# One block for the q, k, v projection and the attention, with the first group's maxima between projection matmuls

### Which function is being tuned?

```python
x = x + 0.5 * lora_ffn(layernorm(x))                 # x: (2, 1024, 512), float32
x = x + sparse_linear(layernorm(x))
x = x + 0.5 * lora_ffn(layernorm(x))
x = x + 0.5 * bin_ffn(layernorm(x))                  # weight = wscale * sign(w) + wbias
# attention on layernorm(x): 32 heads of 16, causal, rotary
q, k, v = (y @ wq, y @ wk, y @ wv)                   # y = layernorm(x)
q, k = rotary(q), rotary(k)
scores = where(causal, q @ k.T / 4, -max)
x = x + (softmax(scores) @ v) @ wo
x = x + 0.5 * bin_ffn(layernorm(x))
```

### What does the change do?

`project_qkv` and `attention` become one function and one block, with every tile at a fixed address of one memory map and the loops written out. The weights of the last layer are parked in DRAM after they are made and read back during attention, so that there is room. PSUM is divided so that the ring has banks of its own in the last four slots. The 48 units of group 0 are issued between the projection matmuls of slots 12 to 15, and the rows of group 0 are loaded after slot 7 is stored.

```diff
-            project_qkv(nc, g)
-        attention(nc, g)
+            qkv_and_attention(nc, g)
...
+            sp.dma_start(g.bin_parts[0], g.w_hi[BIN_FFN][:].bitcast(F32)).then_inc(s_spilled, 16)
+            sp.dma_start(g.bin_parts[1], g.w_lo[BIN_FFN][:].bitcast(F32)).then_inc(s_spilled, 16)
...
+        OPEN = TILES - SUPER
+        OPENING = {OPEN: range(0, 12), OPEN + 1: range(12, 26), OPEN + 2: range(26, 40), OPEN + 3: range(40, NU)}
...
# SyncE
+            for N in range(SLOTS):
+                store(N)
+            all_stored(SLOTS)
+            load(0)
+            for N in range(SLOTS, OPEN):
+                store(N)
+            sp.wait_ge(pair_ready, OPEN)
+            load(1)
+            for N in range(OPEN, LAST):
+                store(N)
+            sp.wait_ge(ring_done, NU + 1)
+            load_max(0)
+            sp.wait_ge(pair_ready, TILES)
+            load(2)
+            store(LAST)
+            sp.wait_ge(products, TILES)
+            sp.dma_start(wo[:], g.wo_in).then_inc(wo_loaded, 16)
...
+                if G == 1:
+                    all_stored(TILES)
+                    sp.dma_start(g.w_hi[BIN_FFN][:].bitcast(F32), g.bin_parts[0]).then_inc(bin_loaded, 16)
+                    sp.dma_start(g.w_lo[BIN_FFN][:].bitcast(F32), g.bin_parts[1]).then_inc(bin_loaded, 16)
...
# TensorE
-            for n, u in enumerate(UNITS):
-                max_unit(u, 0, n, ring[n % NBANK], 0)
-            turn_max(0, NU, ring[NU % NBANK], 1)
+            for N in range(TILES):
+                if N + SUPER < TILES:
+                    turn(N + SUPER)
+                units = list(OPENING.get(N, ()))
+                first = 3 * KC if N == OPEN else 8
+                for m, _ in enumerate(itertools.chain(project_v(N), project_pair(N))):
+                    if units and m >= first and (m - first) % 2 == 0:
+                        n = units.pop(0)
...
+                        max_unit(UNITS[n], 0, n, ring[n % NBANK], 0)
+                    if N == LAST and m == 9 * KC - 2:
+                        pe.wait_ge(ready, 1)
+                        turn_max(0, NU, ring[NU % NBANK], 1)
...
# ScalarE, in attend(G)
+                    if G == 0 and n == 12:
+                        high_and_middle(LAST)
+                    if 1 <= G <= KC and n == 20:
...
+                        nc.scalar.copy(g.w_hi[OUT_PROJ][:, G - 1, :], wo[:, G - 1, :]).then_inc(wo_hi_ready, 1)
-            nc.scalar.copy(g.w_hi[OUT_PROJ][:], wo).then_inc(wo_hi_ready, 1)
...
# VectorE, in slot N
+                for n in units[:6]:
+                    maximum(UNITS[n], 0, n, ring[n % NBANK])
+                if N:
+                    rest_of(N - 1)
+                for n in units[6:]:
+                    maximum(UNITS[n], 0, n, ring[n % NBANK])
+                if N == LAST:
+                    for k in range(4):
+                        negate_step(k, 0, NU)
+                    take_turned(0, NU, ring[NU % NBANK])
+                multiply(N)
```

More of the change, by code:

```diff
@@ L1248, with qkv_and_attention @@
 NEG = -3.0e38
-def attention(nc, g):
+def qkv_and_attention(nc, g):
+    SUPER = 4
+    TOK = SUPER * P
+    HALF = S // P // SUPER
+    AHEAD = SUPER + 2
+    SLOTS = SUPER * HALF
+    PAIRS = [("q", 0), ("q", 1), ("k", 0), ("k", 1)]
+    STORES = 6 * 16
+    LAST = TILES - 1
     NBUF = 3
@@ L1275, in attention @@
-        ident_b = sb("ident_b", [P, P], BF16)
-        causal = sb("causal", [P, P], BF16)
-        behind = sb("behind", [P, D])
-        scores = [ctx.enter_context(nc.psum_tensor(f"att_scores{i}", [P, D], F32)) for i in range(NBANK)]
-        ring = [ctx.enter_context(nc.psum_tensor(f"att_ring{i}", [P, D], F32)) for i in range(NBANK)]
-        o_bank = [ctx.enter_context(nc.psum_tensor(f"att_o{i}", [P, D], F32)) for i in range(2)]
-        ready, wo_loaded, wo_hi_ready, wo_split = (sem(n) for n in ("constants", "wo_loaded", "wo_hi_ready", "wo_split"))
+        w_hi, w_lo = g.qkv_hi, g.qkv_lo
@@ new lines, in qkv_and_attention @@
+        xt_hi = [at(f"xt_hi{u}", 48 + 16 * u, [P, KC, TOK], F32R) for u in range(HALF)]
+        xt_lo = [at(f"xt_lo{u}", 56 + 16 * u, [P, KC, TOK], F32R) for u in range(HALF)]
+        cos = at("cos", 80, [P, S])
+        sin = at("sin", 84, [P, S])
+        xn = [at(f"xn{p}", 88 + 2 * p, [P, D]) for p in range(2)]
+        prod = [at(f"prod{p}", 92 + 8 * p, [P, 4, TOK]) for p in range(2)]
+        parts = [at(f"parts{p}", 108 + 6 * p, [P, 2, 3, TOK], BF16) for p in range(2)]
+        ROWS_AT = (120, 48, 0)
@@ new lines, in qkv_and_attention @@
+        q_rows = [at(f"q_rows{i}", ROWS_AT[i], [P, GH, S], BF16) for i in range(NBUF)]
+        k_rows = [at(f"k_rows{i}", ROWS_AT[i] + 8, [P, GH, S], BF16) for i in range(NBUF)]
+        probs = [at(f"probs{i}", 16 + 16 * i, [P, GH, S]) for i in range(2)]
+        v_rows = [at(f"v_rows{i}", 64 + 4 * i, [P, QT, GH, 32]) for i in range(NBUF)]
+        o_t = at("o_t", 76, [P, S])
+        wo = at("wo", 80, [P, KC, D])
+        g.w_hi[OUT_PROJ], g.w_lo[OUT_PROJ] = at("w_hi_out", 88, [P, KC, D], F32R), at("w_lo_out", 96, [P, KC, D], F32R)
@@ new lines, in qkv_and_attention @@
+        causal = at("causal", 139.5, [P, P], BF16)
+        inv_sum = at("inv_sum", 139.75, [P, 2, QT // 2 * GH])
+        stats = [at(f"stats{i}", 140 + i / 32, [P, 6]) for i in range(4)]
+        mean_var = [at(f"mean_var{i}", 140.125 + i / 32, [P, 2]) for i in range(4)]
+        var_eps = [at(f"var_eps{p}", 140.25 + p / 32, [P, 1]) for p in range(2)]
+        rstd = [at(f"rstd{p}", 140.3125 + p / 32, [P, 1]) for p in range(2)]
+        neg_half = at("neg_half", 140.375, [P, 1])
+        eps = at("eps", 140.40625, [P, 1])
@@ new lines, in qkv_and_attention @@
+        bank = [ctx.enter_context(nc.psum_tensor(f"att_bank{i}", [P, D], F32)) for i in range(8)]
+        xt_bank = [bank[p][:].rearrange("p (c n) -> p c n", c=KC) for p in range(2)]
+        pair_bank = [[bank[4 + 2 * p + e] for e in range(2)] for p in range(2)]
+        ring, scores, o_bank = bank[0:3], bank[4:7], [bank[3], bank[7]]
+        tables_loaded = sem("tables")
+        mv_ready, rstd_ready, xn_ready, xt_ready, hi_ready, lo_ready, v_projected, v_copied = (sem(n) for n in (
+            "mv_ready", "rstd_ready", "xn_ready", "xt_ready", "hi_ready", "lo_ready", "v_projected", "v_copied"))
@@ L1283, in attention @@
+        pair_ready, products, rotated, high, rest, middle, low = (sem(n) for n in (
+            "pair_ready", "products", "rotated", "high", "rest", "middle", "low"))
+        stored = [sem(f"stored{p}") for p in range(2)]
+        ready, wo_loaded, wo_hi_ready, bin_loaded = (sem(n) for n in ("constants", "wo_loaded", "wo_hi_ready", "bin_loaded"))
         rows_loaded = [sem(f"rows_loaded{i}") for i in range(NBUF)]
@@ L1326, in ring_plan @@
                 plan += [("max", u, 1) for u in UNITS[0 if is_first(G) else HU:]]
-                after_next = UNITS[:HU] if not isinstance(G, int) or G + 2 <= last else []
+                after_next = UNITS[:HU] if G + 2 <= last else []
                 plan += [("max", u, 2) for u in after_next[:TURN_LATE]] + [("turn",)]
@@ L1405, in woven @@
             return out
-        def turns(eng, turn):
-            for G in range(GROUPS):
-                turn(G, G % NBUF, G // NBUF)
         def is_last(G):
-            return isinstance(G, int) and G == GROUPS - 1
+            return G == GROUPS - 1
         def is_first(G):
-            return isinstance(G, int) and G == 0
+            return G == 0
         def after(buf, cycle):
@@ new lines, in _, with store @@
+            sp.dma_start(sin[:], g.sin_in).then_inc(tables_loaded, 16)
+            def store(N):
+                b, n = divmod(N, SLOTS)
+                p, u, (which, half) = N % 2, n // SUPER, PAIRS[n % SUPER]
+                sp.wait_ge(low, N + 1)
+                rows = g.scratch[which].rearrange("c (h e f) t -> e c h f t", e=2, f=8)
+                for e in range(2):
+                    for c in range(3):
+                        dst = rows[e, c, half * 16:(half + 1) * 16, :, b * S + u * TOK:b * S + (u + 1) * TOK]
+                        sp.dma_start(dst, parts[p][:, e, c, :]).then_inc(stored[p], 16)
@@ new lines, in all_stored, with load, load_max @@
+            def all_stored(slots):
+                for p in range(2):
+                    sp.wait_ge(stored[p], slots // 2 * STORES)
+            def load(G):
+                load_rows(sp, "q", G, G % NBUF)
+                load_rows(sp, "k", G, G % NBUF)
+            def load_max(G):
+                buf = G % NBUF
+                dst = q_rows[buf][ROWS:ROWS + 3, :, :].rearrange("c h (i t) -> c (h i) t", t=P)
+                sp.dma_start(dst, neg_turned[:]).then_inc(max_loaded[buf], 16)
+            for N in range(SLOTS):
+                store(N)
@@ L1447, in turn @@
+            for G in range(GROUPS):
+                if 1 <= G < GROUPS - 2:
+                    sp.wait_ge(scored, G * NK)
+                    load(G + 2)
                 if not is_last(G):
```

(198 more changed lines are left out.)

336 lines of the change are left out of this document (60 added, 276 removed).

### What does the profiler show before the change?

One profiled execution on the slowest core, in us unless ns is written; L12 is line 12 of the kernel. 1 busy time (PEld: TensorE's weight loads), 2 busy tenths in 40 slices (PEclk: granted clock), 3 DMA queues, 4 the chain that ended last, 5 costly groups with the idle time before them and its releaser, 6 DMA issues. The chain is left out here.

```text
span 1119.3 us, 19996 instructions
## 1 busy us (share of the span) xinstructions
PE 1040.7 (93%) x6366; PEld 643.4 (57%) x6366; DVE 775.1 (69%) x2305; ACT 568.2 (51%) x1186; POOL 284.5 (25%) x518
## 2 busy tenths in 40 slices
PE   5999999999799999078899999999999999999998
PEld 4888878888588787013343444444444434337886
DVE  4777566766556666187888888888888888503464
ACT  3544554433123333005366676777677666773332
POOL 2654984433146566610000000000000000000131
PEclk8999999999899999558899999999999999998999
DMA  8500000000113333644412343443433223000012
GB/s 272 188 1 1 1 2 1 1 1 1 38 38 95 95 84 84 112 94 58 58 28 42 49 59 59 58 58 59 58 53 49 40 44 51 2 1 1 0 66 84
DMA packets 46028, 58.39 MB, mean 52 GB/s; under 512 B 12136, under 2 KB 24808, under 8 KB 45936
## 3 DMA queue, kind: packets, MB, share of 16 engines
q1 hardware_dynamic: 43680, 55.81, 24.4%
q10 hardware_dynamic: 2256, 1.45, 0.9%
HBM read 40.07 MB, written 16.78 MB: 51 GB/s over the span
## 5 line engine op out<-in xcount | busy, mean ns | idle before, releaser
L1563 ACT ACTIVATE att_probs<-att_scores 128x512 f32<-128x512 f32 (+3 forms) x768 | 327.7, 497 | 167.9 <-PE att_scores L1495 155.0
L1619 DVE CUSTOM_DVE_ANT_0 att_ring<-att_ring,att_behind 128x128 f32<-128x128 f32 (+3 forms) x512 | 247.7, 502 | 55.0 <-PE att_ring L1467 37.0
L1467 PE MATMUL att_ring<-att_k_rows,att_q_rows 96*128 96x512 bf16 (+3 forms) x768 | 231.5, 344 | 40.0 <-DMA att_k_rows<-k_parts 32.0
L1491 PE MATMUL att_scores<-att_q_rows,att_k_rows 99*128 99x512 bf16 (+3 forms) x768 | 225.0, 331 | 8.2 <-DMA att_q_rows<-att_neg_turned 3.7
L1623 DVE TENSOR_REDUCE att_part_max<-att_ring 128x1 f32<-128x512 f32 x256 | 176.0, 687 | 7.4 <-PE att_ring L1467 5.8
L1467 PEld LDWEIGHTS att_ring<-att_k_rows,att_q_rows 96*128 96x128 bf16 x768 | 66.0, 98 | 197.2 <-DVE att_part_max L1619 80.8
L1506 PE MATMUL att_o<-att_probs,att_v_rows 128*32 128x512 f32 (+3 forms) x1536 | 160.4, 497 | 0.0
L1588 POOL COPY att_v_rows<-v_then_o 128x512 f32<-128x512 f32 x16 | 9.8, 613 | 454.1 <-PE att_o L1506 454.1
L1491 PEld LDWEIGHTS att_scores<-att_q_rows,att_k_rows 99*128 99x128 bf16 x768 | 73.7, 98 | 76.8 <-ACT att_probs L1563 44.3
L1495 PE MATMUL att_scores<-att_ident_b,att_causal 128*128 128x128 bf16 x512 | 108.0, 220 | 0.0
L298 PE MATMUL ffn_y_bank<-w_hi,ffn_xt_lo 128*128 128x512 f32 x192 | 82.9, 432 | 1.3 <-DVE x L532 0.4
(11 more groups left out here) (174 smaller groups left out, 1856.4 us busy)
## 6 DMA issues: line engine op xcount, KB each, us to landing
att_q_rows<-q_parts SPq DMA_DIRECT2D x96, 128.0 KB, 4.5
att_k_rows<-k_parts SPq DMA_DIRECT2D x90, 128.0 KB, 7.0
q_parts<-qkv_parts SPq DMA_DIRECT2D x48, 128.0 KB, 2.3
k_parts<-qkv_parts SPq DMA_DIRECT2D x48, 128.0 KB, 2.3
x<-in_L_attn_data SPq DMA_DIRECT2D x4, 1024.0 KB, 12.6
out<-x SPq DMA_DIRECT2D x16, 256.0 KB, 2.0
raw<-in_L_ffn_W_base SPq DMA_DIRECT2D x1, 1024.0 KB, 7.7
raw_mask<-in_L_attn_mask SPq DMA_DIRECT2D x1, 1024.0 KB, 8.0
```

The lines of the kernel that those rows point to most:

```text
L1467: nc.tensor.matmul(bank[:, 0:w], q_rows[buf][0:ROWS, h, i * P:(i + 1) * P], k_rows[buf][0:ROWS, h, half * D:half * D + w], start=True, sto ...
L1491: last = nc.tensor.matmul(bank[:, 0:z - a], k_rows[buf][0:ROWS + 3, h, j * P:(j + 1) * P], q_rows[buf][0:ROWS + 3, h, a:z], start=True, st ...
L1563: nc.scalar.activation(probs[j % 2][:, h, a:z], scores[n % NBANK][:, 0:z - a], ACT.Exp, scale=float(HD) ** -0.5).then_inc(exped, 1)
L1619: nc.vector.tensor_tensor_reduce(out=bank[:, 0:w], in0=bank[:, 0:w], in1=behind[:, D - w:D], scale=1.0, scalar=NEG, op0=ALU.add, op1=ALU.m ...
```

### What were the times without the change?

| | before |
|---|---|
| time, median of 3 runs | 1121.35 us (1121.02 to 1121.64) |
| time of the profiled execution | 1121.15 us |
| span of its profile | 1119.3 us |
| TensorE matmul, busy | 1040.7 us (93%) |
| VectorE, busy | 775.1 us (69%) |
| ScalarE, busy | 568.2 us (51%) |
| GpSimd, busy | 284.5 us (25%) |
| mean granted TensorE clock | 0.957 of full |

### Faster or slower?

Change in run time: -4.5%.

| | before | after |
|---|---|---|
| time, median | 1121.37 us (1121.02 to 1121.64) | 1070.75 us (1067.86 to 1072.48) |
| ratio of the times | | 0.9546 (95% interval 0.9525 to 0.9567) |
| time of the profiled execution | 1121.15 us | 1070.41 us |
| span of its profile | 1119.3 us | 1068.2 us |
| TensorE matmul, busy | 1040.7 us (93%) | 1020.4 us (96%) |

The account below looks back on a forecast made before the run. The prediction put the 62.2 us between last projection and first score, with TensorE mostly waiting, wholly on the path. 1121.3 less 43 for the earlier first score plus 2 in the groups gave 1080 us, range 1070 to 1092.

Parts of the forecast that it names:

- the last four slots: Slots 12 to 15, with the 48 maxima moved in: 11, 12, 12 and 10.5 us, 45.5 instead of 36.
- The first score: Start of group 0's scores after the projections: at about 465 us instead of 507.9, 43 us earlier.
- the projections would end: Last projection matmul on TensorE: about 10 us later than before, at 456 instead of 445.7 us.
- The rival forecast: Slots 12 to 15: TensorE gets half its clock, slots grow 35 us, group 0 another 10; 1125 us; slower given 0.03.
- The gap behind the last projection: Last projection to first score: some 9 us remain, as SyncE sends group 0's negated maxima after slot 14's stores.
- The three terms: Before the first score: slot 14's low part ends 2.3 us late, six stores issue in 4.4, maxima land in 3.7.
- its lag: In the last slots: a slot's low part ends 2.3 us into the slot after next.
- 2 us back: Groups 0 to 4: a rest and a split more in group 0, four ScalarE wo copies in groups 1 to 4; 2 us lost.

### Why was the prediction right up to the first score, and 9 us short behind it?

The forecast was 1080 us with a range of 1070 to 1092; 1070.75 lies at its lower end. That the range held it is in part luck: some 9 us of the gain come from an instruction that the change deleted beside all else and that the forecast did not consider, an increment of a semaphore by VectorE. With it put back the kernel took 1079.84 us.

**Where the gain comes from.** Before the change 62.2 us lay between the last projection and the first score. The main cause of the gain is that this gap was emptied to 5.6 us, for which the last four slots took 10.9 us more: the first score comes 44.1 us earlier, of the 51.1 us between the two spans. The runs split the gain of the medians into four parts, each taken away in its turn (the kernel before took 1122.4 us beside them). Weaving the maxima of group 0 into the last four slots is worth 15 us (with them put behind the last slot the kernel took 1085.84 us). Loading the rows of group 0 in the middle of the projections, which one block allows, is worth 18 (with the rows loaded late as well, 1103.43 us). The passage between two blocks, with what else differs, is worth 10; it is what is left to the kernel before without the increment (1113.22 us), and was not taken apart. The last 9 us are that increment, of a semaphore that nobody waited for: put back into the changed kernel it gave 1079.84 us, and taken out of the kernel before it gave 1113.22 instead of 1122.4. The executions of the changed kernel lie up to 4.6 us apart, so each part is known to a few us.

**The first score: right, with two sizes off that met in the middle.** The prediction said that the last four slots would take 45.5 us, because VectorE would have the maxima beside its products, that the projections would end at 456 us, and that the first score would come at 465 us. The slots took 46.1 (11.0, 11.4, 11.6 and 12.1; the last was forecast at 10.5), the projections ended at 458.1, and the score came at 463.7. The rival forecast, that TensorE waiting for banks in these slots would be granted half its clock and the time would be 1125 us, did not come about: the clock stayed whole (1.00 in the windows of all four).

**The gap behind the last projection: the mechanism was right, the size too large.** It was put down to SyncE, which sends the negated maxima behind the six stores of slot 14, at 9 us; it was 5.7. (The three terms that the prediction names for it, 2.3, 4.4 and 3.7 us, add up to 10.4.) With the maxima sent before those stores it was 2.9 us. The low part of slot 14, which the stores wait for, ended 1.3 us before the projections did and not 2.3 us after, since the slots had grown too; the prediction took its lag from the shorter slots. The stores then took 3.8 us to issue, and the score came 3.2 us behind the issue of the maxima.

**The step that failed: "2 us back" from the groups.** The prediction added a rest, a split and four ScalarE copies of wo to group 0 and the four after it, and took the groups for otherwise unchanged. Group 0 did take 1.9 us more. The copies cost nothing that shows: groups 2 to 4 took 30.23 or 30.24 us, as those behind them, and group 1 took 30.62, where the kernel before without the increment, which has no copies there, took 30.64. But the 15 groups behind group 0 became 8.5 us shorter in all: 0.56 us for each of the middle ones. The forecast is wrong by 9 us, and this term accounts for nearly all of them. The cause is `dve.sem_inc(diagonals, 1)`, an instruction in front of each of the 512 diagonal maxima, which the change deleted; the line stood in the diff. In the kernel before it stood between VectorE's wait for a matmul and the maximum, so the wait was on the increment and the maximum came as one more instruction behind it: at one place in a middle group it started 0.58 us after the two matmuls before it started, and 0.42 without the line. That costs nothing where VectorE has work in hand. The Trainium skill, "VectorE: DVE Perf Modes", section "The DRAIN you can't avoid", tells of eight copies that took the same time with a semaphore after each as with one at the end; the rows agree, in that maxima that follow each other keep their spacing (a 128-wide one and the next are 0.25 us apart with and without the line). It costs where VectorE has run out of matmuls and TensorE in turn waits for the bank, with three banks between them. A group has five places of that kind, and TensorE's lead over the same group of the kernel before grows at them by 0.15, 0.15, 0.06, 0.09 and 0.11 us.

**What was not foreseen and cancelled.** The first pair of the projections came 3.6 us later than before. Most of this is a fill of ones by GpSimd, 3.5 us long, ahead of the reciprocals that the first tile needs (VectorE's first normalised tile waited 3.18 us for GpSimd, before 0.47); with the fill moved behind them the pair came 3.0 us sooner. The 11 slots behind it were 2.0 us shorter in all. Moving the fill brought the first score 2.6 us forward and the end not at all, and sending the maxima ahead of the stores brought it 1.9 us forward and the end not at all: group 0 took 49.9 and 49.8 us from its first score to its output instead of 47.5. In both the clock fell to half once more inside group 0, some 13 us behind the first score. In the two kernels with the maxima behind the last slot, the one without this fall took 47.7 us and the one with it 49.7. That the fall is the reason is still only argued, as nothing changed it by itself.

### What carries over to other kernels?

Read every removed line of a diff for the instructions it takes out of a tight loop, also where its description doesn't speak of them: an increment that carries another instruction's wait cost nothing here while its engine had work in hand, and up to 0.15 us each time two engines waited for each other in turn, 9 us in all. A serial stage that is woven into a busy one is worth its length less what the host stage grows by (here, against the kernel with the maxima behind the last slot, the gap before the first score became 25.8 us shorter and the last four slots 12.8 longer, which left 13.0). When a gap in front of a stage has been shortened, look whether that stage also ends earlier: the first score was brought forward by 1.9 and by 2.6 us here, and the end did not move.

### What did the runs show of the hardware?

A VectorE conversion of 128x32 elements, `L1603`, took 1.76 us in the changed kernel, and 0.18 before:

```profile
454.63 2.12 POOL L1494 TENSOR_TENSOR att_parts<-att_prod,att_parts 128x1024 bf16<-128x1024 f32 x1 [3.50 <-ACT att_parts L1435]
455.03 1.76 DVE L1603 TENSOR_SCALAR att_neg_parts<-att_row_max 128x32 bf16<-128x32 f32 x1
```

It ends 0.04 us after GpSimd's subtraction, which it had started inside of. The other kernels bear this out: where the maxima are woven in, the two instructions overlap each time, and the conversion took 1.76 or 1.77 us in all four; with the maxima behind the last slot GpSimd is through with its subtraction long before, and it took 0.18 in both. The Trainium skill, "SBUF — State Buffer", section "Who interferes with whom", names `tensor_scalar` among the operations that can use the port pair that VectorE shares with GpSimd, and says that the one that comes second is blocked for the other's whole instruction; the rows agree. TensorE stood still for 2.27 us in this time, with one projection matmul left, and went on 0.11 us after VectorE had ended the last step of the negated maxima:

```profile
457.26 0.19 DVE L1612 TENSOR_TENSOR att_neg_parts<-att_neg_rest,att_neg_parts 128x32 bf16<-128x32 f32 x1
```

Half the clock goes with idle stretches, but also with one that is mostly busy. The windows of the kernel before, over the 48 maxima, and of the changed kernel, over the gap before the first score:

```profile
477.60:503.00 25.40, 20.50 (x48) 4.89 (x48) 24.35 (x82) 1.90 (x1) 5.06 (x2) 0.50 0.55 104
```

```profile
458.00:464.00 6.00, 0.33 (x2) 0.13 (x2) 2.52 (x5) 0.00 (x0) 4.48 (x8) 0.70 0.73 186
```

The first shows 1.2 GHz (0.50) throughout, after 31.96 us without a matmul, with TensorE busy for 20.5 of 25.4 us and waiting for a free bank ten times, for 3.4 us in all. The second begins at 2.4 GHz and falls in the gap. In the woven slots TensorE waited too (9.73 busy of 12.00 us in the last), came from full work, and kept 2.4 GHz.
